# Windowed attention by row pairs: all masks loaded once, half of the bias spread by ScalarE and half added from the loaded rows, K copied by ScalarE

**Profiler page.** One profiled execution on the slowest core, in us unless ns is written; L12 is line 12 of the kernel. 1 busy time (PEld: TensorE's weight loads), 2 busy tenths in 40 slices (PEclk: granted clock), 3 DMA queues, 4 the chain that ended last, 5 costly groups with the idle time before them and its releaser, 6 DMA issues. The chain is left out here.

```text
span 7590.1 us, 146447 instructions
## 1 busy us (share of the span) xinstructions
PE 6756.7 (89%) x42848; PEld 4634.2 (61%) x42848; DVE 6281.8 (83%) x9625; ACT 5783.1 (76%) x9094; POOL 5374.7 (71%) x3396
## 2 busy tenths in 40 slices
PE   6777889989779999999999999999999999999998
PEld 4656457767546666666666666666666666666666
DVE  4333754444459999999999999999999999999997
ACT  4454112222259999999999999999999999999997
POOL 3333000000049999999999999999999999999997
PEclk9988999999989999999999999999999999999998
DMA  2000000000010000000000000000000000000000
GB/s 71 20 22 22 1 1 0 0 0 0 10 52 10 1 1 1 1 1 2 10 1 1 1 1 1 2 27 1 1 1 1 1 2 2 4 4 4 4 4 6
DMA packets 75943, 56.06 MB, mean 7 GB/s; under 512 B 50776, under 2 KB 73464, under 8 KB 75032
## 3 DMA queue, kind: packets, MB, share of 16 engines
q1 hardware_dynamic: 72512, 53.88, 2.5%
q10 hardware_dynamic: 3288, 0.33, 0.0%
HBM read 37.80 MB, written 16.37 MB: 7 GB/s over the span
## 5 line engine op out<-in xcount | busy, mean ns | idle before, releaser
L1524 POOL TENSOR_TENSOR a_s<-a_s,a_v 128x784 f32<-128x784 f32 x1568 | 2912.8, 1858 | 321.6 <-ACT a_s L1735 305.7
L1560 PE MATMUL a_right_sides<-a_s,diag_d 128*128 128x392 f32 x6272 | 2294.0, 509 | 9.1 <-POOL a_s L1524 1.0
L1560 PEld LDWEIGHTS a_right_sides<-a_s,diag_d 128*128 128x128 f32 x6272 | 1136.7, 191 | 1057.5 <-POOL a_s L1524 306.7
L1656 DVE SCALAR_TENSOR_TENSOR a_kan<-a_s,spline_c,a_kan 128x784 f32<-128x784 f32 x1568 | 1622.9, 1035 | 51.6 <-issue 0.6
L1583 PEld LDWEIGHTS a_weighed<-a_V,a_probT 112*128 112x128 f32 x10976 | 1374.7, 193 | 162.2
L1517 POOL TENSOR_TENSOR a_inner<-a_inner,a_x 128x784 f32<-128x784 f32 x784 | 1458.6, 1860 | 0.0
L1583 PE MATMUL a_weighed<-a_V,a_probT 112*128 112x65 f32 x10976 | 1365.5, 270 | 0.0
L1735 ACT ACTIVATE a_s<-a_v 128x784 f32<-128x784 f32 x1568 | 1335.0, 852 | 4.7
L1726 ACT ACTIVATE a_v<-a_a 128x784 f32<-128x784 f32 x1568 | 1335.9, 852 | 0.3
L1572 PE MATMUL a_turned<-ident,a_prob 128*112 128x128 f32 x5488 | 856.7, 279 | 228.4 <-ACT a_probT L1742 226.6
L1627 DVE TENSOR_SCALAR a_x<-a_scores 128x392 f32<-128x392 f32 x1568 | 877.7, 560 | 20.1 <-PE a_scores L1547 20.1
(11 more groups left out here) (192 smaller groups left out, 6842.1 us busy)
## 6 DMA issues: line engine op xcount, KB each, us to landing
rows<-bias_rows_dram SPq DMA_DIRECT2D x112, 91.0 KB
X<-in_x_dram SPq DMA_DIRECT2D x4, 1568.0 KB, 13.7
a_q<-q_dram SPq DMA_DIRECT2D x392, 16.0 KB, 2.0
mask<-in_window_mask_dram SPq DMA_DIRECT2D x56, 98.0 KB
v_dram<-V SPq DMA_DIRECT2D x14, 227.5 KB, 2.3
a_V<-v_dram SPq DMA_DIRECT2D x4, 796.2 KB
q_dram<-Q SPq DMA_DIRECT2D x14, 224.0 KB, 1.9
k_dram<-K SPq DMA_DIRECT2D x14, 224.0 KB, 1.9
```

The lines of the kernel that those rows point to most:

```text
L1524: eng.tensor_tensor(s, s, v, ALU.mult).then_inc(cubed, 1)
L1560: mm = eng.matmul(up[:, j, 0:SUB], steps[i][:, :], cubes[g][:, SUB * j:SUB * (j + 1)], start=(i == 0), stop=(i == 1))
L1656: eng.scalar_tensor_tensor(F, banked((s1, s2)[j][g][:, :]), c[:, 3 + j:4 + j], F, ALU.mult, ALU.add).then_inc(left_added, 1)
```

**Starting point.**

- median of 3 runs: 7592.06 us (7589.86 to 7595.02)
- the profiled execution: 7591.81 us, span 7590.1 us
- mean granted TensorE clock: 0.974
- PE / DVE / ACT / POOL busy: 89% / 83% / 76% / 71%
- row pairs, first to last mask, image 1: 93.3 to 284.7 us
- row pairs, first to last mask, image 2: 478.0 to 669.9 us

**Task.**

```python
qkv = jnp.einsum('oc,bchw->bohw', qkv_w, x) + qkv_b[None, :, None, None]
q, k, v = (qkv[:, :C], qkv[:, C:2 * C], qkv[:, 2 * C:])
q = q * scale                                   # nh = 8 heads of hd = 32
k_g = unfold(k)[:, :, attn_idx]                 # the 49 keys of each query's window
v_g = unfold(v)[:, :, attn_idx]
attn = jnp.einsum('bnld,bnldk->bnlk', qh, k_g)
attn = attn + relative_bias[bias_idx]           # one value per head, query place and key
out = jnp.einsum('bnlk,bnlkd->bnld', attn, v_g)
out = jnp.einsum('oc,bchw->bohw', proj_w, out) + proj_b[None, :, None, None]
```

**Change tried.** All 28 masks are loaded in one DMA into a tile of 25 KB a partition, at the start of the query projection of each image, and stay there. The load of a tile's bias rows now waits for the add two tiles back. ScalarE spreads the bias of the second half of the heads alone (four heads, and the narrow last part in one instruction). VectorE adds the first half's bias straight from the loaded rows, with a broadcast, head by head. The copy of K moves from VectorE to ScalarE, behind the spreading. K and V get PSUM tiles of their own.

```diff
-        row_pairs0(nc, m, b, xn, Q, O, mask_dram, bias_dram)
+        mask = keep("mask0", [TILE, TILES, COLS])
+        project_queries0(nc, m, b, xn, Q, O, qb, scale, mask, mask_dram)
+        row_pairs0(nc, m, b, xn, Q, O, mask, bias_dram)
...
+            @block.sync                                   # in project_queries0
+            def _(sp):
+                sp.dma_start(mask[:, :, :], mask_dram.rearrange("t p c -> p t c")).then_inc(mask_loaded, 16)
+                sp.wait_ge(mask_loaded, 16)
...
-        bias = [sb(f"bias{r}", [TILE, 4, HALVES, COLS]) for r in range(2)]
-        kvp = [ps(f"kvp{r}", [P, 512]) for r in range(2)]
+        bias = [sb(f"bias{r}", [TILE, 4, COLS]) for r in range(2)]
+        kp = [ps(f"kp{r}", [P, 512]) for r in range(2)]
+        vp = ps("vp", [TILE, HALVES * P])
...
+        def cells(view):
+            return view.rearrange("p (y x w) -> p y x w", y=WS, x=WS)
+        def margin(view):
+            return view.rearrange("p h (x w) -> p h x w", w=WIN)[:, :, 1:WS, :]
+        def by_place(r):
+            window = rows[r][:, 0:WS * WIN * HEADS0].rearrange("p (y w e) -> p y w e", y=WS, w=WIN)
+            beside = rows[r][:, WS * WIN * HEADS0:].rearrange("p (w s e) -> p e s w", w=WIN, e=HEADS0)
+            return window, beside
...
                 def load(eng, t, r, turn):
-                    eng.wait_ge(masked, t + 1)
-                    eng.dma_start(mask[r][:, :], mask_dram[bass.ds(t, 1)].rearrange("t p c -> p (t c)")).then_inc(tables_loaded[r], 16)
+                    eng.wait_ge(scores_added, t + 1)
                     eng.wait_ge(bias_ready, t + 1)
...
+                def copy_inputs(eng, t, r, turn):         # ScalarE
+                    eng.wait_ge(v_made, t + 1)
+                    eng.activation(xt[r][:, :, :], xn[:, :, bass.ds(TILE * t, TILE)], ACT.Copy).then_inc(xt_ready, 1)
+                    eng.wait_ge(k_made, t + 2)
+                    eng.wait_ge(scores_added, t + 1)
+                    for f in range(HALVES):
+                        eng.activation(kt[r][:, f, :], kp[r][:, f * TILE:(f + 1) * TILE], ACT.Identity, bias=m.qkvb[:, 2 + f:3 + f]).then_inc(kt_ready, 1)
+
+                def spread_bias(eng, t, r, turn):
+                    eng.wait_ge(rows_loaded[r], 32 * (turn + 1))
+                    eng.wait_ge(scores_added, t + 1)
+                    window, beside = by_place(r)
+                    for h in range(4):
+                        eng.activation(cells(bias[r][:, h, 0:WS * WS * WIN]), window[:, :, :, 4 + h].unsqueeze(2).to_broadcast([TILE, WS, WS, WIN]), ACT.Copy)
+                    eng.activation(margin(bias[r][:, :, WS * WS * WIN:]), beside[:, 4:8, :, :], ACT.Copy).then_inc(bias_ready, 1)
...
                 def stage(eng, t, r, turn):
+                    spread_bias(eng, t, r, turn)
+                    copy_inputs(eng, t, r, turn)
...
-                    eng.wait_ge(tables_loaded[r], 48 * (turn + 1))          # GpSimd
                     eng.wait_ge(scores_added, t + 3)
-                    eng.tensor_tensor(a, a, mask[r][:, :].unsqueeze(1).to_broadcast([TILE, 8, COLS]), ALU.mult).then_inc(masked, 1)
+                    eng.tensor_tensor(a, a, mask[:, bass.ds(t, 1), :].to_broadcast([TILE, 8, COLS]), ALU.mult).then_inc(masked, 1)
...
-                    eng.wait_ge(kv_made, t + 3)                             # VectorE
-                    for f in range(HALVES):
-                        eng.tensor_scalar(kt[r][:, f, :], kvp[r][:, f * TILE:(f + 1) * TILE], m.qkvb[:, 2 + f:3 + f], None, ALU.add).then_inc(kv_ready, 1)
-                    eng.tensor_tensor(vt[r][:, :], kvp[r][0:TILE, 2 * TILE:2 * TILE + 2 * P], m.vbias[0:TILE, :], ALU.add).then_inc(kv_ready, 1)
+                    eng.wait_ge(v_made, t + 3)
+                    eng.tensor_tensor(vt[r][:, :], vp[:, :], m.vbias[0:TILE, :], ALU.add).then_inc(vt_ready, 1)
                     eng.wait_ge(scores_made, t + 1)
+                    eng.wait_ge(rows_loaded[r], 32 * (turn + 1))
                     eng.wait_ge(bias_ready, t + 3)
-                    eng.tensor_tensor(A[r][:, :, :, :].rearrange("p h f c -> p h (f c)"), scp[0:TILE, :, 0:HALVES * COLS],
-                                      bias[r][:, :, :, :].rearrange("p h f c -> p h (f c)"), ALU.add).then_inc(scores_added, 1)
+                    window, beside = by_place(r)
+                    eng.tensor_tensor(A[r][:, :, 1, :], scp[0:TILE, :, COLS:2 * COLS], bias[r][:, :, :], ALU.add)
+                    for h in range(4):
+                        eng.tensor_tensor(cells(A[r][:, h, 0, 0:WS * WS * WIN]), cells(scp[0:TILE, h, 0:WS * WS * WIN]),
+                                          window[:, :, :, h].unsqueeze(2).to_broadcast([TILE, WS, WS, WIN]), ALU.add)
+                    eng.tensor_tensor(margin(A[r][:, :, 0, WS * WS * WIN:]), margin(scp[0:TILE, :, WS * WS * WIN:COLS]), beside[:, 0:4, :, :],
+                                      ALU.add).then_inc(scores_added, 1)
```

More of the change, by code:

```diff
@@ L413, in attention0, with project_queries0 @@
         qb = keep("qb0", [P, HALVES])
-        project_queries0(nc, m, b, xn, Q, O, qb, scale)
-        row_pairs0(nc, m, b, xn, Q, O, mask_dram, bias_dram)
+        mask = keep("mask0", [TILE, TILES, COLS])
+        project_queries0(nc, m, b, xn, Q, O, qb, scale, mask, mask_dram)
+        row_pairs0(nc, m, b, xn, Q, O, mask, bias_dram)
         border0(nc, m, b, xn, Q, O)
         project_out0(nc, m, b, O)
-def project_queries0(nc, m, b, xn, Q, O, qb, scale):
+def project_queries0(nc, m, b, xn, Q, O, qb, scale, mask, mask_dram):
     with ExitStack() as st:
@@ L424, in project_queries0 @@
         qp = [st.enter_context(nc.psum_tensor(f"qp{i}_{b}", [P, 8, IMG], F32)) for i in range(4)]
-        normed, cleared, q_made, q_placed, qb_ready = (sem(n) for n in ("xn_ready", "cleared", "q_made", "q_placed", "qb_ready"))
+        normed, cleared, q_made, q_placed, qb_ready, mask_loaded = (sem(n) for n in ("xn_ready", "cleared", "q_made", "q_placed", "qb_ready", "mask_loaded"))
         with nc.Block() as block:
+            @block.sync
+            def _(sp):
+                sp.dma_start(mask[:, :, :], mask_dram.rearrange("t p c -> p t c")).then_inc(mask_loaded, 16)
+                sp.wait_ge(mask_loaded, 16)
             @block.vector
@@ L484, in _, with row_pairs0 @@
                 act.wait_ge(q_placed, HALVES * CHUNKS)
-def row_pairs0(nc, m, b, xn, Q, O, mask_dram, bias_dram):
+def row_pairs0(nc, m, b, xn, Q, O, mask, bias_dram):
     with ExitStack() as st:
@@ L497, in row_pairs0 @@
         rows = [sb(f"rows{r}", [TILE, BIAS_ROW]) for r in range(2)]
-        mask = [sb(f"mask{r}", [TILE, COLS]) for r in range(2)]
-        bias = [sb(f"bias{r}", [TILE, 4, HALVES, COLS]) for r in range(2)]
+        bias = [sb(f"bias{r}", [TILE, 4, COLS]) for r in range(2)]
         A = [sb(f"A{r}", [TILE, 4, HALVES, COLS]) for r in range(2)]
-        kvp = [ps(f"kvp{r}", [P, 512]) for r in range(2)]
+        kp = [ps(f"kp{r}", [P, 512]) for r in range(2)]
+        vp = ps("vp", [TILE, HALVES * P])
         scp = ps("scp", [P, 4, 512])
         op = ps("op", [P, 512])
[L506 to L509, removed]
+        xt_ready, qt_ready, k_made, v_made, kt_ready, vt_ready, margin_zeroed, scores_made, scores_added, o_made, o_added = (
+            sem(n) for n in ("xt_ready", "qt_ready", "k_made", "v_made", "kt_ready", "vt_ready", "margin_zeroed", "scores_made",
+                             "scores_added", "o_made", "o_added"))
+        masked, bias_ready, bias_zeroed = sem("masked"), sem("bias_ready"), sem("bias_zeroed")
+        rows_loaded = [sem(f"rows_loaded{r}") for r in range(2)]
         def ramp(eng, front, back):
@@ L535, in load @@
                 def load(eng, t, r, turn):
-                    eng.wait_ge(masked, t + 1)
-                    eng.dma_start(mask[r][:, :], mask_dram[bass.ds(t, 1)].rearrange("t p c -> p (t c)")).then_inc(tables_loaded[r], 16)
+                    eng.wait_ge(scores_added, t + 1)
                     eng.wait_ge(bias_ready, t + 1)
                     for q in range(2):
-                        eng.dma_start(rows[r][q * IMG:(q + 1) * IMG, :], bias_dram[bass.ds(2 * t + GRID * q, IMG), :]).then_inc(tables_loaded[r], 16)
+                        eng.dma_start(rows[r][q * IMG:(q + 1) * IMG, :], bias_dram[bass.ds(2 * t + GRID * q, IMG), :]).then_inc(rows_loaded[r], 16)
                 ramp(sp, load, nothing)
@@ L544, in _ @@
             def _(act):
-                def stage(eng, t, r, turn):
-                    eng.wait_ge(kv_made, t + 1)
-                    eng.activation(xt[r][:, :, :], xn[:, :, bass.ds(TILE * t, TILE)], ACT.Copy).then_inc(xt_ready, 1)
-                    eng.wait_ge(tables_loaded[r], 48 * (turn + 1))
-                    eng.wait_ge(scores_added, t + 1)
-                    for h in range(4):
-                        for f in range(HALVES):
[L552 to L561, removed]
@@ L562, in _ @@
+                def stage(eng, t, r, turn):
```

(48 more changed lines are left out.)

**Effect.** The edit hardly moved the run time (-0.3%).

The changed kernel takes 7565.49 us (median of 9 runs, 7561.45 to 7572.87), the kernel before 7589.22 us (9 runs, 7580.99 to 7595.02). The ratio is 0.997, with a 95% interval of 0.996 to 0.998: faster by 24 us. 58 us had been forecast.

A forecast was written before the change was run, and what follows sets the result against it. The row-pair loop was taken as bound by a two-tile ring, 14.0 us before and 11.6 after, put at 6.05 us a tile for the slower clock; 56 x 1.04 saves 58 us, giving 7534 us, range 7500 to 7568.

The forecast's parts named there:

- a ring of two tiles: Row-pair loop: a closed chain of waits sets the time for two tiles; 14.0 us before, 6.05 us a tile after.
- The ring before ran through mask, fetch, spreading and add: Row-pair loop before: fetch wait 3.1 us, spreading 4.8, VectorE's add 2.03, GpSimd's mask 4.00; 14.0 us for two tiles.
- The new ring is mask, weighting, K products, V products, scores, add: Changed row-pair loop, from one add's end to that of the second tile after it: 11.6 us, including 0.5 of hand-overs.
- Weighting 1.0, K products 1.2, V products 1.05: TensorE's three stages on the new ring, in us, between the 4.1 us mask and the scores of 1.05 us.
- a granted clock of 0.83: TensorE's clock, read in one stretch before the change: some products run slower, so 6.05 us a tile was taken.
- The add, 2.7 us for six instructions: VectorE's add on the new ring: six instructions estimated as 1.1 + 4 x 0.35 + 0.25 us, against 2.03 before.
- Fetch, spreading and xt bind as much as the weighting: Rows' branch of the new ring: fetch 2.6, spread 2.2, xt 0.4 reach the K products at 5.2 us against 5.1.
- All masks load unseen: Start of each image: 2.7 MB of masks load in 24 us, hidden under about 33 us of normalising and query products.

**Why the forecast was right in its direction and wrong in its size.**

The forecast was 58 us faster, from a ring of two tiles (a chain of waits that closes on itself after two tiles) that would shrink from 14.0 to about 12.1 us. The kernel became 24 us faster and the ring is 13.5 us on average. **The main cause of the small gain is TensorE's clock.** In the changed loop TensorE idles 3.1 to 3.3 us in every ring and then works at the slower of its two levels (1.2 GHz, against 2.4). Weighting, K products and V products stand one behind the other on the ring. They take 1.72, 2.05 and 1.86 us instead of 0.96, 1.15 and 1.03, which is 2.5 us in 14; in about every third ring the weighting stays fast and the other two do not. With seven useless matmuls put into that idle time the granted clock rose from 0.79 to 0.97, the ring fell to 11.5 us and the kernel to 7517.6 us, where the kernel before took 7578.1: 60 us less, about what had been forecast.

The Trainium skill, TensorE: Matmul & The Clock Gate, "What's actually happening", states that the default state is throttled and that activity releases the throttle, with 1.2 and 2.4 GHz as the only two levels. The traces here agree: the K products come at 1.15 us or 2.05, with a few groups in between, and the same kernel runs them faster when it is given more matmuls.

Step by step:

- *The ring before ran through mask, fetch, spreading and add.* Right. Taking the mask loads out of that loop alone, with one mask tile for all, moved the pace from 7.1 to 6.14 us and the time by 54 us. And the kernel before gained nothing from a faster TensorE: with extra matmuls the clock rose to 0.98 and the ratio was 0.9996. Those matmuls take TensorE's time themselves, but the spreading then ends only 0.1 to 0.3 us ahead of the scores, so it holds the pace near 7.1 us in any case.
- *The new ring is mask, weighting, K products, V products, scores, add.* Right in its order. In the ring from 132.46 to 146.44 us, from start to start, these take 4.23 + 1.65 + 1.85 + 1.79 + 1.27 us, and the add with its hand-over 3.19.
- *Weighting 1.0, K products 1.2, V products 1.05.* This is the step that failed. They took 1.72, 2.05 and 1.86 us behind the idle stretch. The forecast's durations are those of fast products. It did note a granted clock of 0.83, but allowed 0.5 us a ring for it, where the slow level costs up to 2.5 us. The rest of its sum held: with the products fast the ring took 11.5 us, where the terms without that allowance add up to 11.6.
- *The add, 2.7 us for six instructions.* It is 2.95: each 196-element add takes 0.49 us alone, not the 0.35 estimated, though four in a row take 1.71. It lies on the ring, but its length showed in the pace only while the clock was high. With a single add of 2.02 us the changed kernel kept its pace (6.70 us), the granted clock falling to 0.75; with the clock held up as well, the pace went from 5.7 to 5.4 us.
- *Fetch, spreading and xt bind as much as the weighting.* They do not hold the loop: with xt copied first the pace stayed at 6.73 us. In the changed kernel xt is ready 1.0 us before the K products start in most rings; with the products fast it is 0.3 us, so there the two are nearly level, as forecast. But xt behind the spreading lengthens the entry into an image's loop (10.2 us with xt first, 12.9 in the changed kernel), which was not foreseen.
- *All masks load unseen.* Right, and with room: 2744 KB land in 13.5 us, where 24 were allowed for, and the second image's projection takes 29.9 us against 29.7.

The parts of the change do not add up. The loads taken out of the loop gave 54 us. With the rest of the change on top, but K still copied by VectorE, the kernel was 10 us slower than before (ratio 1.0012, 1.0003 to 1.0022). The K copy by ScalarE brought it to 0.997. So the parts between, the bias split meant to relieve ScalarE and what came with it, cost what the loads gave. One thing that goes with it is seen in the traces: TensorE's idle stretch before the weighting is 1.26 us in the kernel before without the mask loads, 2.33 us with the split, and 3.31 us when the K copy also leaves VectorE. The last is still a gain, since it takes the copy off the ring. The six adds are not the whole loss: the changed kernel with a single add still idled 2.96 us and kept a pace of 6.70 us, against 6.14. One small piece can be read off the rows: before the change the scores waited for the V copy as well, and with K and V in PSUM tiles of their own they wait for the K copy only, which lets them come sooner and so adds to TensorE's idle time. Which of the pieces (the halved spreading, the six adds, the fetch that waits for the add, the order on ScalarE, the separate tiles) does most was not separated, and that they work through the clock is argued, not shown.

**What to carry to other kernels.**

A ring that is opened at one wait closes on the next one; if that runs through TensorE, price its products at the slow clock wherever it has to idle ahead of them, and look for a row of that length in the trace before. Shortening another engine's stage on such a ring may give nothing: here TensorE's granted clock fell from 0.79 to 0.75 with the shorter add and took the gain back. Fill the gap with matmuls (useful ones, if there are any) first, and then shorten. Take the parts of a change one by one where they feed the same ring: here the fetch freed from the mask, tried with a single mask tile, was alone worth twice the whole.

**What the runs showed of the hardware.**

TensorE's products came slow behind idle stretches of a few microseconds. After 1.26 us they were slow in some rings and fast in others. After 2.1 to 2.3 us the K products were slow in every ring of the first image (1.77 to 2.05 us), the weighting in some. After 3.31 us the K and V products were slow in every ring of the first image and the weighting in about two of three. After 2.96 us, in the changed kernel with a single add, even the scores at the end of the row were slow (1.56 us), and the granted clock was the lowest of all, 0.75 against 0.79. So a longer stretch does not always mean a lower clock; what else decides is open.

In the first image VectorE normalises 3136 columns while GpSimd clears tiles. In the changed kernel both begin within 0.04 us of each other:

```profile
49.60 0.71 POOL L443 MEMSET Q<- 128x732 f32 x1 [46.15 <-POOLq L124]
...
49.64 2.31 DVE L437 TENSOR_SCALAR xn<-X,rstd,nbias 128x3136 f32<-128x3136 f32 x1 [1.93 <-PEq L124]
50.24 1.76 POOL L444 MEMSET Q<- 128x12 f32 x1
50.29 7.08 POOL L445 MEMSET O<- 128x6428 f32 x1
51.87 5.51 DVE L438 TENSOR_SCALAR qb<-qkvb 128x2 f32<-128x2 f32 x1
```

VectorE got through in 2.31 us and GpSimd's tiny clearing took 1.76 us; in the kernel before, the same clearing took 0.11 us and VectorE 7.74. The Trainium skill, SBUF — State Buffer, "Who interferes with whom", says that the two share a port pair for such instructions and that the order of issue decides who blocks. On the sharing the trace agrees: two columns on VectorE then took 5.51 us, until the long clearing was over. Over nine kernels the first image's normalising took 2.31 us in four and 7.74 in five. Of the six kernels with the masks loaded at the start, four had the short time and two the long one, and the kernel before had the short time in its second image, so these 5 us are not the work of the change. What tips it is not seen: GpSimd's first clearing starts 0.04 or 0.05 us ahead of VectorE in all nine.
